# Two places for the halves of h, six masks on VectorE, and q and k of the first batch loaded in two parts from three queues

**Trace summary.** How to read it: one execution, slowest core, us unless ns; L and a number is a source line. 1 busy time by engine, 2 the same in 40 slices (tenths; PEclk the granted TensorE clock), 3 DMA queues, 4 the chain that set the end, 5 groups by cost and what they waited for, 6 DMA issues and landing times.

```text
span 1341.8 us, 34033 instructions
## 1 busy us (share of the span) xinstructions
PE 1247.8 (93%) x11846; PEld 856.3 (64%) x11846; DVE 1154.9 (86%) x2700; ACT 1136.5 (85%) x2227; POOL 899.4 (67%) x1337
## 2 busy tenths in 40 slices
PE   3689998999999999999999999899999999899898
PEld 2456755677656775577755776567765777557555
DVE  6599999888898989889898888988899898887884
ACT  5499888988898888988889888898889888898792
POOL 6656667766687666866677766876668666684562
PEclk8799999999999999999999999999999999999999
DMA  8586647566675665668666675676656667842332
GB/s 260 150 178 141 158 116 146 127 145 159 123 150 132 152 145 133 131 134 162 142 131 134 131 163 127 141 127 154 150 128 141 142 147 149 166 96 68 95 68 56
DMA packets 467082, 184.54 MB, mean 138 GB/s; under 512 B 361568, under 2 KB 456160, under 8 KB 466912
## 3 DMA queue, kind: packets, MB, share of 16 engines
q1 hardware_dynamic: 466336, 181.31, 61.3%
q10 hardware_dynamic: 576, 1.05, 0.4%
HBM read 64.82 MB, written 33.55 MB: 73 GB/s over the span
## 4 chain that ended last, share of the span: by engine, by line
PE 61%; issue 10%; ACT 10%; DVE 8%; POOL 6%; DMA 3%; SPq 1%; DVEq 0%; ACTq 0%; POOLq 0%
PE t_ps L780 16%; PE s_ps L769 11%; PE o_ps L802 9%; PE side_ps L955 7%; PE side_ps L858 4%; ACT probs L1023 3%; PE o_ps L808 3%; PE side_ps L917 3%; PE side_ps L889 2%; ACT probs_t L1031 2%; POOL probs L1425 2%; DVE probs L1248 2%; ACT h L1049 2%; DVE probs L1230 1%; PE o_ps L817 1%
## 5 line engine op out<-in xcount | busy, mean ns | idle before, releaser
L1230 DVE CUSTOM_DVE_ANT_0 probs<-s_ps,mask_add 128x1024 f32<-128x1024 f32 x504 | 615.2, 1221 | 126.4 <-PE s_ps L769 121.1
L1023 ACT ACTIVATE probs<-probs,neg_max 128x1024 f32<-128x1024 f32 x504 | 583.1, 1157 | 94.6 <-DVE neg_max L1230 93.3
L1425 POOL TENSOR_TENSOR probs<-probs 128x256 f16<-128x256 f32 x504 | 349.0, 693 | 336.9 <-DVE probs L1248 336.2
L780 PEld LDWEIGHTS t_ps<-ident,probs 128*128 128x128 f32 x3024 | 352.4, 141 | 176.5 <-issue 77.6
L780 PE MATMUL t_ps<-ident,probs 128*128 128x128 f32 x3024 | 425.0, 275 | 41.1 <-ACT probs_t L1031 33.8
L1031 ACT COPY probs_t<-t_ps 128x512 f32<-128x512 f32 x512 | 298.0, 582 | 47.7 <-PE t_ps L780 41.7
L769 PE MATMUL s_ps<-k_op,q_op 128*128 128x512 f16 x1024 | 308.1, 383 | 12.7 <-DMA k_op<-qk_next 9.2
L1239 DVE COPY probs_t<-t_ps 128x256 f32<-128x256 f32 x512 | 211.2, 413 | 2.4 <-PE t_ps L780 2.0
L802 PE MATMUL o_ps<-probs_t,v_op 128*32 128x256 f32 x3072 | 205.1, 385 | 4.3 <-DVE o L1261 4.1
L1248 DVE CAST probs<-probs 128x256 f16<-128x256 f32 x504 | 186.3, 370 | 1.6 <-ACT probs L1023 1.3
L769 PEld LDWEIGHTS s_ps<-k_op,q_op 128*128 128x128 f16 x1024 | 86.8, 98 | 100.7 <-DVE neg_max L1230 44.1
(11 more groups left out here) (106 smaller groups left out, 1405.0 us busy)
## 6 DMA issues: line engine op xcount, KB each, us to landing
x_in<-in_x SPq DMA_DIRECT2D x62, 256.0 KB, 3.0
probs_t<-probs SPq DMA_TRANSPOSE x512, 2.5
qk_other<-qk SPq DMA_DIRECT2D x32, 256.0 KB, 2.5
out<-base SPq DMA_DIRECT2D x32, 256.0 KB, 2.4
v_next<-m SPq DMA_DIRECT2D x24, 256.0 KB, 2.4
v_op<-v_next SPq DMA_DIRECT2D x16, 384.0 KB, 3.7
qk_next<-qk SPq DMA_DIRECT2D x24, 256.0 KB, 2.6
q_op<-qk_next SPq DMA_DIRECT2D x20, 256.0 KB, 3.6
```

The source lines that it names most:

```text
L780: mm = pe.transpose(t_ps[:, half, P * j:P * j + P], probs_of(u)[:, P * k:P * k + P], ident32[:, :])
L1023: nc.scalar.activation(at, at, ACT.Exp, bias=neg_max[:, u:u + 1], scale=-1.0, accum_out=row_sum[:, u:u + 1]).then_inc(r.sems["exp"], 1)
L1230: nc.vector.tensor_tensor_reduce(out=probs_of(u), in0=s_ps[:, u % 2, :], in1=mask_add[:, 2 * qb + qt, :], scale=-1.0, scalar=3e38, op0=ALU ...
L1425: nc.gpsimd.tensor_tensor(probs16[:, u % 4, 1, :], probs_of(u)[:, KT * P:N], probs16[:, u % 4, 0, :], ALU.subtract).then_inc(r.sems["plo"], 1)
```

**Old kernel.**

- median of 3 runs: 1346.94 us (1345.12 to 1351.03)
- the profiled execution's own time: 1343.61 us
- its span in the trace: 1341.8 us, granted TensorE clock 0.991
- TensorE busy: 1247.8 us, 93%
- VectorE busy: 1154.9 us, 86%
- ScalarE busy: 1136.5 us, 85%
- GpSimd busy: 899.4 us, 67%
- first scores of the first batch: start 50.69 us after the start of the span

**Task.**

```python
h = jnp.maximum(_layernorm(x, axis=-1), 0.0)
q, k, v = (split_heads(h @ W.T + b) for W, b in ((Wq, bq), (Wk, bk), (Wv, bv)))   # 8 heads of 32
scores = jnp.einsum('bhqd,bhkd->bhqk', q, k) * scale
scores = jnp.where((adj == 0)[None, None], -jnp.inf, scores)
out = jnp.einsum('bhqk,bhkd->bhqd', softmax(scores), v)
x = x + merge_heads(out) @ Wo.T + bo
h = jnp.maximum(_layernorm(x, axis=-1), 0.0)
a = adj.astype(x.dtype); deg = a.sum(axis=1)
x = x + deg[None, :, None] * (h @ Wi.T + b) + jnp.einsum('ij,bjo->bio', a, h @ Wj.T)
```

**Patch.** h's halves get a second place in the set-up: odd pairs use rows 2 and 3 of msg16, which are not yet in use, and the transposes count on two semaphores, so a pair waits for the transpose of the pair before last. VectorE makes masks 0 to 5 and GpSimd masks 6 and 7; the first unit's copies into probs_t wait for the first six masks, and unit 8's for the other two. GpSimd issues eight loads, of q_op and k_op for nodes 0 to 767, once the stores of pairs 0 to 2 have landed; SyncE and ScalarE load nodes 768 to 1023 where they loaded all 1024. The first scores wait for both.

```diff
+DVE_MASKS = 6
+FIRST_NODES = 3 * 2 * P
...
         out["ht"] = 16 * norms
+        if self.front and not self.own:
+            out["ht"] = out["ht1"] = 16 * norms // 2
...
+    def turned_h(self, order):
+
+        if self.before:
+            return self.count("ht", 16 * order + 16)
+        return self.count(("ht", "ht1")[order % 2], 16 * (order // 2) + 16)
+
...
+        def h16_of(r, order):
+
+            return msg16[:, 2:4, :, :] if r is SETUP and order % 2 else h16
+
         def h_lo(eng, r, order):
+            halves = h16_of(r, order)
             eng.wait_ge(*r.count("hhi", order + 1))
-            eng.tensor_tensor(h16[:, 1, :, :], h32[:, :, :], h16[:, 0, :, :],
+            eng.tensor_tensor(halves[:, 1, :, :], h32[:, :, :], halves[:, 0, :, :],
                               ALU.subtract).then_inc(r.sems["hlo"], 1)
...
                         for rows in range(4):
-                            load_qk(0, 0, r.sems["qk0"], 0, rows)
+                            load_qk(0, 0, r.sems["qk0"], 0, rows, slice(FIRST_NODES, N))
...
                 if u == 0:
                     pe.wait_ge(*r.count("qk0", 0))
+                if u == 0 and r is ROUNDS[0]:
+                    pe.wait_ge(s_qkfirst, 16 * QK_DMAS)
...
                 if r is ROUNDS[0] and u == 0:
-                    act.wait_ge(s_mask, NT)
+                    act.wait_ge(s_mask, DVE_MASKS)
+                if r is ROUNDS[0] and u == 8:
+                    act.wait_ge(s_maskpool, NT - DVE_MASKS)
...
                         for rows in range(4):
-                            rows_of_qk(act, 0, 0, r.sems["qk0"], 1, rows)
+                            rows_of_qk(act, 0, 0, r.sems["qk0"], 1, rows, slice(FIRST_NODES, N))
...
+            def adj_mask(t):
+                dve.wait_ge(s_adjload[t], 16)
+                nc.vector.tensor_scalar(mask_add[:, t, :], adj_raw[:, t, :], 0.0, NEG, ALU.is_equal,
+                                        ALU.mult).then_inc(s_mask, 1)
...
             def h_hi(r, order):
                 dve.wait_ge(*r.count("relu", order + 1))
-                if r.known("ht", order):
+                if r is not SETUP:
                     dve.wait_ge(*r.count("ht", 16 * order))
-                nc.vector.tensor_copy(h16[:, 0, :, :], h32[:, :, :]).then_inc(r.sems["hhi"], 1)
+                elif order >= 2:
+                    dve.wait_ge(*r.turned_h(order - 2))
+                nc.vector.tensor_copy(h16_of(r, order)[:, 0, :, :], h32[:, :, :]).then_inc(r.sems["hhi"], 1)
...
                     side(r, s)
+                    if r is SETUP and s - 1 in ADJ and ADJ.index(s - 1) < DVE_MASKS:
+                        adj_mask(ADJ.index(s - 1))
                     if r is SETUP and s - 1 in ADJ:
                         adj_turned(ADJ.index(s - 1))
...
-                    if r is SETUP and s - 1 in ADJ:
+                    if r is SETUP and s - 1 in ADJ and ADJ.index(s - 1) >= DVE_MASKS:
                         adj_mask(ADJ.index(s - 1))
+                    if r is SETUP and s == FRONT_ALONE[2][1] + 1:
+                        pool.wait_ge(*r.count("qkept", 64))
+                        pool.wait_ge(*r.count("kkept", 32))
+                        for which in (1, 0):
+                            for rows in range(4):
+                                rows_of_qk(pool, 0, 0, s_qkfirst, which, rows, slice(0, FIRST_NODES))
```

More of the change, by code:

```diff
@@ L386, in gnn_kernel @@
         s_adj16 = sem("s_adj16")
+        s_qkfirst = sem("s_qkfirst")
         s_mask = sem("s_mask")
+        s_maskpool = sem("s_maskpool")
         s_adjtp = sem("s_adjtp")
@@ L418, in gnn_kernel @@
             "side",
-            "ht",
+            "ht", "ht1",
             "qk32",
@@ L598, in turn_h @@
                 sp.dma_start_transpose(turned_of(r, r.plan.norms[order]).rearrange("p a t c n -> p (a t c) n"),
-                                       h16[:, :, :, :].rearrange("p a t c -> p (a t c)")
-                                       ).then_inc(r.sems["ht"], 16)
+                                       h16_of(r, order)[:, :, :, :].rearrange("p a t c -> p (a t c)")
+                                       ).then_inc(r.turned_h(order)[0], 16)
             def keep_qk(r, n, which, b):
@@ L868, in group_of_q_and_k @@
                     pe.wait_ge(s_wlo, 1)
-                    pe.wait_ge(*r.count("ht", 16 * n + 16))
+                    pe.wait_ge(*r.turned_h(n))
                 bank_read(r, kind, n)
@@ L1227, in mask_scores @@
                     dve.wait_ge(*r.count("plo", before + 1))
-                if r is ROUNDS[0]:
+                if r is ROUNDS[0] and 2 * qb + qt < DVE_MASKS:
                     dve.wait_ge(s_mask, 2 * qb + qt + 1)
+                elif r is ROUNDS[0]:
+                    dve.wait_ge(s_maskpool, 2 * qb + qt + 1 - DVE_MASKS)
                 nc.vector.tensor_tensor_reduce(
@@ L1237, in copy_half @@
                 if r is ROUNDS[0] and u == 0:
-                    dve.wait_ge(s_mask, NT)
+                    dve.wait_ge(s_mask, DVE_MASKS)
+                if r is ROUNDS[0] and u == 8:
+                    dve.wait_ge(s_maskpool, NT - DVE_MASKS)
                 nc.vector.tensor_copy(probs_t[:, u // 8 % 2, hh, 4:KT, P * qt:P * qt + P],
@@ L1395, in adj_mask @@
                 nc.gpsimd.tensor_scalar(mask_add[:, t, :], adj_raw[:, t, :], 0.0, NEG, ALU.is_equal,
-                                        ALU.mult).then_inc(s_mask, 1)
+                                        ALU.mult).then_inc(s_maskpool, 1)
             def repeat_inverse(r, k):
```

**Outcome.** Change in run time: -0.38%.

The changed kernel takes 1343.47 us (median; 1340.38 to 1345.38), the kernel before 1347.46 us beside it. The ratio is 0.9962, with a 95% interval of 0.9949 to 0.9975: 0.4% faster, some 4 to 5 us. The profiled execution's span is 1338.5 us. It is the fastest of the thirteen (1340.38 us), so its marks are those of a good execution; the profiled one of the kernel before took 1343.61 us.

A forecast was written before the change was run, and what follows sets the result against it. The set-up, added whole to the time, was bounded by q and k's way back through HBM; loads and v's store ending near 46.5 us instead of 51 save 4.5 us, giving 1342.5 us, range 1336.5 to 1348.

The forecast's parts named there:

- the masks' cost on VectorE: Set-up: four of six masks stand ahead of the last pair's halves on nearly full VectorE, costing about 4.9 us.
- what h's second place gives: Set-up: the second place for h takes away a 2.54 us wait on the first transpose.
- the last store lands at 39 to 40 us: Set-up: the last pair's store starts some 2 us later, with fewer bytes ahead, landing near 39 to 40 us.
- the early start of three quarters of the bytes: Set-up: GpSimd starts these q and k loads near 34 to 35 us, on half idle DMA engines; 4.5 us gained.
- k_op and v are done near 46.5 us: Set-up: at 212 GB/s, loads and the store of v end near 46.5 us instead of 51.
- the rounds behind keep the saving: Rounds after the set-up: they should keep the 4.5 us gained for k_op and v.
- the slower case: Set-up: eight GpSimd issues at 4 us each put scores about 16 us later, 1363 us; slower had chance 0.07.

**Why the prediction was right, and where its reasons were not.**

The forecast was 1342.5 us, 4.5 us saved in the set-up; 1343.47 us was measured, 4.0 us under the kernel beside it. A pair of kernels cut to two of the eight rounds differ by 4.15 us (392.25 and 388.10), so the gain is in the set-up, as forecast. The steps behind the number did not hold as well: one was mis-sized, and the reason given for the gain is contradicted by the traces and the short kernels.

The main cause is made of two parts. First, the last pair's q and k land in HBM earlier, so the loads start at 36.4 us instead of 38.95 (36.3 instead of 39.7 in the short pair): some 2.5 to 3.3 us. Second, with part of the loads in GpSimd's queue, the time from SyncE's first load to the mask of the third unit of the first batch is 14.9 to 16.5 us in six executions, where with two queues it was 18.9 to 19.9 us in five: 3.5 us between the two full kernels, 2.4 between the two short ones. In the full kernels the two parts make the 6.05 us by which the third unit's mask starts earlier, of which 4.3 are left at the last unit. With either part taken out, no gain can be told from nothing: without GpSimd's loads the ratio to before was 0.9987 (0.9972 to 1.0003), with one place for h 0.9993 (0.998 to 1.0006).

- **That the masks' cost on VectorE outweighs what h's second place gives, and the last store lands at 39 to 40 us.** Mis-sized. A mask was taken at 1.22 us, from a PSUM copy of the same number of elements; it took 0.69 us, so the four ahead of the last pair cost 2.8 us and not 4.9. The second place let the fourth pair's high half of h start 3.1 us earlier (18.25 against 21.32 us), where 2.5 had been counted. The last pair's low half ended at 33.1 us, as before (33.4), not 2 us later. The store then landed in 2.78 us instead of 5.10. The likely reason, which no run tested alone, is that it met fewer bytes: the last three loads of the adjacency matrix, which SyncE issues behind the transposes of h, were issued at 23.3 us instead of 26.7, and the DMA engines were down to a share of 0.73 between 30 and 35 us (1.06 before). The landing was 36.4 us. With the masks moved but one place for h the loads started at 39.1 to 40.4 us. With two places but all masks on GpSimd they started at 39.1 us; there GpSimd's own loads had started 0.4 us ahead of the last store, which took 4.58 us, so this run does not show that the masks' place alone costs the time.
- **That the early start of three quarters of the bytes is the gain.** By the traces and the short kernels this is the step that failed. It expected GpSimd 4 to 5 us ahead of SyncE; it was 1.1 us ahead (35.33 and 36.42 us), as the last store came earlier. And with GpSimd's loads made to wait for the last store too, the short kernel took 386.2 us, not more than the 388.1 us of the changed one. Against that, the full kernel with the same edit left no gain that can be told from nothing (ratio to before 0.9995, 0.9982 to 1.0008). Its profiled execution had the third unit 4.3 us earlier and kept 3.15 us of it to the last unit, but took 1341.43 us, 3.4 us under the median of its twelve. Why the median shows no gain stays open, and with it how much of the time the early start is worth in the full kernel.
- **What GpSimd's queue gives in its place.** SyncE stores v behind its loads, in the same queue. With 1 MB of loads ahead, the first store of v landed 12.0 to 12.9 us after the first load; with 256 KB ahead, 6.6 to 6.8 us (GpSimd not early) or 7.9 to 9.6 us (early). The second store of v is issued when the first has landed; ScalarE needs both to free its buffers, and its copies, the first side piece and the third unit hang on the second. That one landed 14.2 to 15.1 us after the first load with two queues and 10.0 to 12.2 us after it with three. Between the two full kernels this is 2.4 us of the 3.5; the rest is behind it, 0.7 us of it a faster side piece. The bytes did not become faster: with three queues and none early the scores still started 11.7 to 11.8 us after the first load, where two queues took 11.7 to 12.8. The Trainium skill ("DMA: Bandwidth & Descriptors", section "Issuing engines are not separate DMA queues") says that transfers issued from several engines share the same 16 DMA engines and interleave; for the start of the scores the traces agree (11.7 us either way). The Trainium skill, on the same page in the section "Queues, rings and completion order", says that each DMA engine takes turns between the queues it has work for. The traces fit that: with less ahead of it in its own queue the first store of v landed earlier (6.6 us against 12.0), and where the second one met GpSimd's loads, with nothing ahead in its own queue, it took 5.6 us, against 2.1 with those loads done. No run moved the store of v alone, to another queue or ahead of SyncE's loads, which would have tested this reading directly.
- **That k_op and v are done near 46.5 us.** Held: the first store of v at 46.0 us, the scores at 47.4 us. What an early start moves is seen where GpSimd's loads were 5 us ahead of SyncE's, with all masks on GpSimd: the scores started 7.4 us after SyncE's first load, where with none early it was 11.7, but the second store of v landed only 2.2 us earlier (10.0 against 12.2) and the third unit's mask started 1.2 us earlier (14.9 against 16.1). That the rounds behind keep the saving held in part: 4.3 of 6.05 us.
- **That the slower case needs GpSimd to issue slowly.** It issued a load in 0.55 to 0.8 us, not 4. What did make the kernel slower was GpSimd's other work: with all eight masks left on it, five of them stood behind the loads, v's low half slipped from 49.4 to 57.3 us, and the kernel took 1351.1 us, ratio 1.0024 (1.0007 to 1.0041). The masks had to move for the loads to fit; alone they gave nothing (ratio 1.0, 0.9988 to 1.0011).

So the closeness of the number was in part luck: the last store was about 3 us better than thought, and by the traces the early start was worth much less than thought, and the two errors nearly cancelled.

**What to carry to other kernels.**

Where a small transfer that frees a buffer stands in a queue behind large loads, moving the loads to another engine's queue can be worth something by itself, without an earlier start: look at what stands ahead of it in its own queue, not only at the sum of the bytes. Follow each consumer of a stage (here the scores and v's copies) to the transfer that ends its wait, since a saving counts only up to the next of them: the first store of v landed 3.0 us sooner with none of the loads early than in the changed kernel (6.6 against 9.6 us), but the second one did not. Price an operation that moves to another engine by a row with the same kind of operands; a copy out of PSUM (1.22 us) was a poor stand-in for an operation from SBUF to SBUF (0.69 us).

**What the runs showed of the hardware.**

The mask of 128x1024 took 3.6 to 4.0 us on GpSimd and 0.69 us on VectorE; beside GpSimd's masks, one of VectorE's took 1.37 us and in another execution one took 1.51, while others kept 0.68 to 0.79. After 9.2 us of idle TensorE in the kernel before, the granted clock was 0.50 from 47 to 55 us (1.2 GHz, the lower of its two levels), and the first side piece of twelve matmuls took 2.74 us. After 6.4 us in the changed kernel it was 0.55 from 47 to 51 us and 1.00 from 51 us on (2.4 GHz), and the piece took 2.06 us, which is 0.7 us of the second part of the gain. That does not go by the length of the idle time alone: in the short changed kernel TensorE was idle for 4.7 us, the clock was 0.50 from 47 to 51 us and 0.63 from 51 to 55, and the piece took 2.74 us. One kernel's profiled executions put the start of its loads up to 2.3 us apart (38.42 and 36.13 us), so a mark from one execution alone does not rank two kernels that are 2 us apart.
